# Turning count blocks on VectorE instead of TensorE, in a four-layer graph network

## The edit

VectorE reads a strip in place and turns it in squares of 32x32, in four pieces, one for each group of 32 columns of every block; each piece is stored by one DMA in rows of 3200 bytes. The turned squares do not make whole turned blocks: a piece holds 32 source nodes of all 25 tiles. The last layer therefore takes its nodes in groups that hold 32 rows of each of four tiles (the 25th tile, which has no partners, is loaded first, in pieces of 128 bytes). The rows of the other summand are moved into the same order by 16 DMAs, the output is stored in four parts for each group, and the addition of the old features goes from VectorE's last stage to GpSimd, with the bias, in the stage before.

```diff
-        counts = nc.dram_tensor("counts", [USED, P, STRIP], F32).ap()
+        counts = nc.dram_tensor("counts", [USED, P // SQ, P, USED * SQ], F32).ap()
...
+        GROUPS = [(FOURS, 0)] + [(q, a) for q in range(FOURS) for a in range(P // SQ)]
...
+                for b in range(4 if j is not None else 0):
+                    sp.wait_ge(counts_turned, j * 4 + b + 1)
+                    sp.dma_start(counts[STRIPS[j], b, :, :], turned_counts[b].rearrange("p h l -> p (h l)")
+                                 ).then_inc(unit_stored[b], 16)
...
                 if j is not None and 4 <= j + 2 < USED:
-                    sp.wait_ge(counts_turned, (j + 1) * QPT)
+                    sp.wait_ge(neighbours, k + 1)
                     load_strip(j + 2)
...
-            def load_nodes(h):
-                sp.dma_start(node_cols[h % 3], counts[h, :, :]).then_inc(node_in[h % 3], 16)
+            def load_nodes(i):
+                q, a = GROUPS[i]
+                for b in range(4):
+                    part = node_cols[i % 3][b * SQ:(b + 1) * SQ, :].rearrange("p (t l) -> p t l", l=P)
+                    if q < FOURS:
+                        sp.dma_start(part, counts[:, b, a * SQ:(a + 1) * SQ, q * P:(q + 1) * P].rearrange("t x e -> x t e")
+                                     ).then_inc(node_in[i % 3], 16)
+                    else:
+                        for last in range(4):
+                            rows = slice(last * SQ, (last + 1) * SQ)
+                            sp.dma_start(part[:, :, rows], counts[:, b, rows, q * P:].rearrange("t x e -> x t e")
+                                         ).then_inc(node_in[i % 3], 16)
...
+            sp.wait_ge(evacuated, 2 + 4 * NT)
+            for a in range(4):
+                for n in range(4):
+                    sp.dma_start(rest[n * SQ:(n + 1) * SQ, a:4 * FOURS:4, :],
+                                 aux[a * SQ:(a + 1) * SQ, n:4 * FOURS:4, :]).then_inc(rest_in, 16)
...
-                keep(2, L3P)(p)
+                for a in range(2):
+                    pool.wait_ge(staged, p * 2 + (L3P * NT + a + 1))
+                    pool.tensor_tensor(one(feat, p * 2 + a), stage[:, a, :], bias_bc[:, 7 * D:8 * D],
+                                       ALU.add).then_inc(kept, 1)
...
-            def turn_counts(q):
-                _, at, count = QUADS[q]
-                if q >= 2:
-                    pe.wait_ge(counts_out, q - 1)
-                for n in range(count):
-                    tr = pe.transpose(ps[:, 6 + q % 2, n * P:(n + 1) * P], strip_of(q // QPT)[:, at + n, :], ident[:])
-                tr.then_inc(counts_turned, 1)
...
+            def turn_counts(j):
+                if j >= 2:
+                    v.wait_ge(strip_in[j % 2], 16 * (j // 2))
+                for b in range(4):
+                    if j >= 1:
+                        v.wait_ge(unit_stored[b], 16 * j)
+                    v.transpose(turned_counts[b], strip_of(j)[:, :, b * SQ:(b + 1) * SQ]).then_inc(counts_turned, 1)
+
             mean_of, scale_of = negated_mean(0, pair_at), scale(0, pair_at)
             for t in range(NT + 2):
+                if strip_at(t) is not None:
+                    turn_counts(strip_at(t))
...
-                v.tensor_scalar(one(feat, h), one(aux, h), mv[:, h, 0:1], rstd[:, h:h + 1], ALU.subtract,
+                v.tensor_scalar(new_rows(h), rest_rows(h), mv[:, h, 0:1], rstd[:, h:h + 1], ALU.subtract,
                                 ALU.mult).then_inc(out_ready, 1)
```

More of the change, by code:

```diff
@@ L43 @@
 STRIP = USED * P
+SQ = 32
+FOURS = (USED - 1) // 4
 BLK = 32
@@ L210, in within @@
                 words *= n
-            flat = tensor[:] if len(tensor.shape) == 2 else tensor[:].rearrange("p t f -> p (t f)")
+            names = "tabc"[:len(tensor.shape) - 1]
+            flat = tensor[:].rearrange(f"p {' '.join(names)} -> p ({' '.join(names)})") if len(names) > 1 else tensor[:]
             flat = flat[0:shape[0], at:at + words]
@@ L280, in gnn_kernel @@
         done_at = stage_xT[0:1, 0:WINS].bitcast(I32)
-        turned_counts = mask[:].rearrange("p s g d -> p (s g d)").rearrange("p (b c) -> p b c", b=4)
+        turned_counts = [within(mask, 0, [P, USED, SQ]), within(mask, 4 * GRP * P // 4, [P, USED, SQ]),
+                         within(maskT, 0, [P, USED, SQ]), within(pairs, GRP * P, [P, USED, SQ])]
         early_strips = [within(aux, n * STRIP, [P, USED, P]) for n in range(2)]
@@ L321, in gnn_kernel @@
         strip_in = [sem(f"strip_in{n}") for n in range(2)]
-        quad_stored = [sem(f"quad_stored{n}") for n in range(4)]
+        unit_stored = [sem(f"unit_stored{n}") for n in range(4)]
+        rest_in = sem("rest_in")
         node_in = [sem(f"node_in{n}") for n in range(3)]
@@ L369, in gnn_kernel @@
         neighbours, taken = sem("neighbours"), sem("taken")
-        counts_turned, counts_out = sem("counts_turned"), sem("counts_out")
+        counts_turned = sem("counts_turned")
         nodes_summed, nodes_taken = sem("nodes_summed"), sem("nodes_taken")
@@ L401, in gnn_kernel @@
         TILES = [LAST, NT - 1] + STRIPS[1:]
-        QUADS = [(t, at, min(4, USED - at)) for t in STRIPS for at in range(0, USED, 4)]
-        QPT = len(QUADS) // USED
+        PARTS = [(at, min(4, USED - at)) for at in range(0, USED, 4)]
+        QPT = len(PARTS)
+        GROUPS = [(FOURS, 0)] + [(q, a) for q in range(FOURS) for a in range(P // SQ)]
         KEEP = 2
@@ L411, in node_tile, with rest_rows, new_rows @@
             return 2 * pair_at(at // 2) + at % 2
+        rest = feat
+        def rest_rows(i):
+            return aux[:, LAST, :] if i == 0 else rest[:, 4 * GROUPS[i][0] + GROUPS[i][1], :]
+        def new_rows(i):
+            return feat[:, LAST, :] if i == 0 else aux[:, 4 * GROUPS[i][0] + GROUPS[i][1], :]
         def strip_at(k):
@@ L488, in _ @@
                 j = strip_at(k)
[L489 to L499, removed]
+                if k == 0:
+                    sp.wait_ge(spread_known, 1)
+                    load_strip(2)
+                    load_strip(3)
+                for b in range(4 if j is not None else 0):
+                    sp.wait_ge(counts_turned, j * 4 + b + 1)
+                    sp.dma_start(counts[STRIPS[j], b, :, :], turned_counts[b].rearrange("p h l -> p (h l)")
+                                 ).then_inc(unit_stored[b], 16)
                 at_x = k - 2
@@ L520, in _ @@
             sp.wait_ge(rows_stored, 16)
+            sp.wait_ge(unit_stored[3], 16 * USED)
             load_dst(0)
@@ L534, in _ @@
             sp.dma_start(bias_bc, bias.partition_broadcast(P)).then_inc(in_x1, 16)
-            def load_nodes(h):
-                sp.dma_start(node_cols[h % 3], counts[h, :, :]).then_inc(node_in[h % 3], 16)
+            def load_nodes(i):
[10 more added lines that the diff above has]
+                                         ).then_inc(node_in[i % 3], 16)
             for n in range(4):
-                sp.wait_ge(quad_stored[n], 16 * ((len(QUADS) + 3 - n) // 4))
-            load_nodes(0)
+                sp.wait_ge(unit_stored[n], 16 * USED)
+            with nc.allow_non_contiguous_dma(reason="the counts of the last tile, 128 bytes each"):
+                load_nodes(0)
             with sp.Fori(0, NPAIR) as p:
@@ L550, in _, with store_out @@
             load_nodes(2)
[L552 to L555, removed]
-            late = 4
[L558 to L565, removed]
+            sp.wait_ge(evacuated, 2 + 4 * NT)
[3 more added lines that the diff above has]
+                                 aux[a * SQ:(a + 1) * SQ, n:4 * FOURS:4, :]).then_inc(rest_in, 16)
+            def store_out(i):
+                q, a = GROUPS[i]
+                sp.wait_ge(out_ready, i + 1)
+                if q == FOURS:
+                    sp.dma_start(out[LAST * P:N, :], new_rows(i)[0:TAIL, :]).then_inc(out_stored, 16)
+                    return
+                for n in range(4):
+                    row = (4 * q + n) * P + a * SQ
+                    sp.dma_start(out[row:row + SQ, :], new_rows(i)[n * SQ:(n + 1) * SQ, :]).then_inc(out_stored, 16)
+            late = 4
+            for i in range(3, USED):
+                sp.wait_ge(nodes_summed, i - 2)
+                load_nodes(i)
+                if i >= late:
+                    store_out(i - late)
+            for i in range(USED - late, USED):
+                store_out(i)
+            sp.wait_ge(out_stored, 16 * (4 * USED - 3))
         @block.gpsimd
@@ L635, in _ @@
                 pool.wait_ge(tile_stored[n], 32 * ((NT + 3 - n) // 4))
-            pool.wait_ge(counts_turned, USED * QPT)
+            pool.wait_ge(counts_turned, 4 * USED)
+            pool.wait_ge(neighbours, NT)
             pool.wait_ge(x1_stored, 16 * NPAIR)
@@ L759, in normalise_to_stage @@
                 return step
[L761 to L767, removed]
             def turned_tile_out(x_tile):
@@ L776, in _ @@
             for k in range(NT + 2):
[L777 to L789, removed]
```

(24 more changed lines are left out.)

## What the kernel has to compute

```python
edge_index = jnp.stack([src, dst])
x = _layernorm(x + _L0_gnn_ref(x, edge_index, L0_gnn_W, L0_gnn_b), axis=-1)          # normalised sum of neighbours
x = _layernorm(x + _L1_gnn_ref(x, src, dst, ...), axis=-1)                           # attention over the edges
x = _layernorm(x + _L2_gnn_ref(x, edge_index, L2_gnn_weight, ...), axis=-1)          # attention over heads
x = _layernorm(x + _L3_gnn_ref(x, L3_gnn_W1, L3_gnn_b1, L3_gnn_W2, L3_gnn_b2, edge_index), axis=-1)

def _L3_gnn_ref(x, W1, b1, W2, b2, edge_index):
    dst = edge_index[0]
    nbr = edge_index[1]
    n = x.shape[0]
    agg = jax.ops.segment_sum(x[nbr], dst, num_segments=n)
    cnt = jax.ops.segment_sum(jnp.ones((nbr.shape[0],), x.dtype), dst, num_segments=n)
    mean = agg / jnp.maximum(cnt, 1.0)[:, None]
    return x @ W1.T + b1 + mean @ W2.T + b2
```

## Baseline

| | before |
|---|---|
| median of three runs | 2147.63 us |
| the profiled execution, its span | 2147.66 us, 2145.9 us |
| TensorE (PE) busy | 1594.8 us, 74% |
| VectorE (DVE) busy | 1224.4 us, 57% |
| ScalarE (ACT) busy | 886.1 us, 41% |
| GpSimd (POOL) busy | 534.3 us, 25% |
| DMA | 337.13 MB, 157 GB/s over the span |
| strip stage (after its first strips) | 520 to 936 us |
| last stage | 1870 to 2146 us |

### Its profile

The page is one execution under the profiler, slowest core; times in us unless marked ns, Lnnn a source line. Parts: engine busy times, 40 slices in busy tenths (PEclk is TensorE's granted clock), DMA queues, the critical chain, the costliest instruction groups (busy, mean ns, idle before and its releaser), DMA issues.

```text
span 2145.9 us, 27983 instructions
## 1 busy us (share of the span) xinstructions
PE 1594.8 (74%) x6952; PEld 1160.2 (54%) x6952; DVE 1224.4 (57%) x3066; ACT 886.1 (41%) x2889; POOL 534.3 (25%) x582
## 2 busy tenths in 40 slices
PE   5845566569999999976787778787730703899998
PEld 3632222227878787844555556555510502788887
DVE  7567787883111111126999999999977704422222
ACT  1223565652323232310777667775747703500000
POOL 0010000000000000007777777777401363100000
PEclk8656776779999999986999998999875856999999
DMA  4001332324767676637777777777630120144442
GB/s 156 0 20 62 127 153 123 153 93 148 223 200 225 201 220 206 215 97 252 242 242 240 238 238 232 238 241 239 204 126 0 61 50 21 62 163 166 166 166 75
DMA packets 177707, 337.13 MB, mean 157 GB/s; under 512 B 19089, under 2 KB 122907, under 8 KB 168219
## 3 DMA queue, kind: packets, MB, share of 16 engines
q1 hardware_dynamic: 141867, 222.07, 30.8%
q0 software_dynamic: 35712, 113.55, 17.5%
HBM read 236.31 MB, written 99.66 MB: 157 GB/s over the span
## 4 chain that ended last, share of the span: by engine, by line
PE 51%; DVE 24%; issue 14%; ACT 5%; DVEq 2%; DMA 2%; POOL 1%; ACTq 1%; SPq 0%; POOLq 0%
PE ps L1130 13%; PE ps L1021 12%; DVE maskT L1378 5%; PE ps L1058 5%; DVE acc L1541 4%; PE ps L1069 3%; DVE mask L1366 3%; PE ps L1005 3%; PE ps L975 3%; PE ps L992 2%; PE ps L996 2%; PE ps L889 1%; ACT arena L806 1%; DVE pairs L1517 1%; POOL arena L643 1%
## 5 line engine op out<-in xcount | busy, mean ns | idle before, releaser
L643 POOL DMA_INDIRECT arena<-vq_table,srcT x416 | 421.6, 1014 | 169.1 <-issue 99.4
L806 ACT ACTIVATE arena<-arena 128x64 f32<-128x64 f32 x1664 | 398.5, 334 | 0.4
L1058 PE MATMUL ps<-aux,maskT 128*128 x832 | 252.4, 433 | 57.6 <-DVE maskT L1496 49.7
L1069 PE MATMUL ps<-arena,mask 128*128 128x260 f32 x832 | 254.2, 420 | 30.9 <-DVE acc L1541 20.3
L1021 PE MATMUL ps<-acc,arena 128*128 128x256 f32 x1150 | 274.2, 379 | 0.0
L1130 PE MATMUL ps<-acc,arena 128*128 128x257 f32 x1250 | 271.1, 380 | 0.5 <-DVEq L1749 0.5
L975 PE MATMUL ps<-maskT,mask 128*128 128x400 bf16 x600 | 177.7, 437 | 117.6 <-DVE maskT L1378 84.0
L1130 PEld LDWEIGHTS ps<-acc,arena 128*128 128x128 f32 x1250 | 237.4, 190 | 34.2 <-DVEq L1749 0.9
L1058 PEld LDWEIGHTS ps<-aux,maskT 128*128 128x128 f32 x832 | 169.0, 214 | 121.1 <-issue 97.7
L1021 PEld LDWEIGHTS ps<-acc,arena 128*128 128x128 f32 x1150 | 209.6, 190 | 44.7 <-issue 22.5
L766 ACT COPY mask<-ps 128x512 f32<-128x512 f32 (+1 forms) x175 | 94.0, 540 | 326.6 <-PE ps L1005 305.5
(11 more groups left out here) (327 smaller groups left out, 2027.4 us busy)
## 6 DMA issues: line engine op xcount, KB each, us to landing
arena<-counts SPq DMA_DIRECT2D x25, 1600.0 KB, 6.7
counts<-mask SPq DMA_DIRECT2D x150, 256.0 KB, 2.9
counts_t<-aux SPq DMA_DIRECT2D x23, 1600.0 KB, 5.2
arena<-counts_t SPq DMA_DIRECT2D x23, 1600.0 KB, 7.6
pairs<-dst_rows SPq DMA_DIRECT2D x104, 256.0 KB, 4.8
vq_table<-arena SPq DMA_DIRECT2D x26, 256.0 KB, 2.0
arena<-vq_table,srcT POOLq DMA_INDIRECT x416, 4.3
l_table<-acc SPq DMA_DIRECT2D x13, 264.0 KB, 2.2
```

Of the source, the lines that this page charges most:

```text
L643: pool.indirect_dma_start(out=slots[:, i % SLOTS, :], out_offset=None, in_=vq_table, in_offset=bass.IndirectOffsetOnAxis(ap=srcT[:, i:i + ...
L806: ins = nc.scalar.mul(rows, rows, slots[:, i % SLOTS, D + h:D + h + 1])
L1058: mm = pe.matmul(ps[:, q % 3, n * D:(n + 1) * D], maskT[:, s % 2 * QUAD + q % 2 * 2 + n, :], aux[:, bass.ds(tiles[q % 4 * 2 + n], 1), :].r ...
L1069: pe.matmul(ps[:, 3 + i % 3, 0:D + H], mask[:, i // GRP % 2, i % GRP, :], slots[:, i % SLOTS, 0:D + H], start=True, stop=True).then_inc(v_ ...
```

## Timing with the edit

Change in run time: -2.8%.

The changed kernel takes 2087.91 us (median of four runs, 2085.04 to 2089.2) where the kernel before took 2147.13 us on the same chip: a ratio of 0.9722, 95% interval 0.9705 to 0.9738. That is 59.2 us, or 2.8%, faster. The profiled execution took 2085.04 us with a span of 2083.5 us, 62.4 us less than the profiled span of before.

The account below looks back on a forecast made before the run. TensorE was taken to bound the kernel in both the strip stage and the last stage. 2147.6 - 67 for the turns + about 4 for refilling and odd waits = 2084 us, range 2073 to 2112.

Parts of the forecast that it names:

- TensorE's own time for the turns: Strip stage: TensorE's turned blocks cost 0.108 us each, 2.7 us a strip, and nothing else bounds that path.
- VectorE had the room: Strip stage: VectorE turns four pieces a strip at 1.0 us each; 7 us of work fits a period near 15.4 us.
- The loads kept up: Strip stage: about 3.7 MB a strip in 15.4 us, 240 GB/s against 202; loads should keep up, with little slack.
- all 625 turns come off the path: Strip stage, all 25 strips: removing TensorE's 625 turns saves some 67 us, nearly all of it off the end.
- moving the addition to GpSimd saves 0.5 us at the tail: Kernel's tail: giving the addition of the old features to GpSimd saves 0.5 us.
- refilling and odd waits: Whole kernel: an allowance of about 4 us added to the forecast time.
- The feared loads: Last stage: short-piece loads take 14 us instead of 6.7, TensorE waits 3 us per group; about 2190 us; slower 0.09.
- the reordering of the rows: Last stage: no new wait beyond one or two microseconds around moving the rows into the new order.

## Looking back

### Why the prediction was right, and where its sum was not

The forecast was 2084 us within 2073 to 2112, faster with a chance of 0.87; measured were 2087.91 us.

**The main cause is TensorE's own time for the turns.** The strip stage before was TensorE's without gaps (415.77 of 416.00 us busy), and 25 of its operations for each strip only turned counts. The prediction priced one at 0.108 us from two starts in the timeline and expected nothing else to bound the stage once they were gone. Both held: the 23 later strips went from 415.0 to 351.4 us, 63.6 us less, where 575 turns at that price are 62.1. With TensorE turning the blocks again, into PSUM that nobody reads, and all else of the change kept, they took 414.1 us and the kernel 2150.47 us. So the longer stores, the loads issued earlier and ScalarE's missing copies bring nothing by themselves. Whether the loads would have kept up without the longer stores was not tried.

**VectorE had the room.** Forecast were 1.0 us a turn and 7 us of work in a period of 15.4 us. Measured are 0.97 us a turn, started 0.9 us apart, and 149.01 us in 23 strips, 6.5 us in a period of 351.4 / 23 = 15.3 us. TensorE was busy for 355.00 of 355.00 us, so the layer norm that now waits behind the turns came in time. With the turns left out, the later strips took the same 351.4 us.

**The loads kept up** at 239 GB/s, where 240 were forecast; the DMA engines' share was 0.67, before 0.66.

**The step that failed: that all 625 turns come off the path.** The 50 of the first two strips did not. These strips went from 38.7 to 41.8 us instead of getting 5.4 us shorter. There TensorE isn't the limit: VectorE waits 6.2 us for the first strip's stores, which queue behind two loads of 1600 KB, and the first pair's layer norm waits with it. TensorE idles (28.35 of 38.00 us busy, before 33.27 of 38.00), and its granted clock, 1.00 over that stretch before, is 0.87 on average (behind 5.6 us of idleness it is 0.50, the lower of its two levels, from 501 to 505 us). With the turns left out the strips still took 42.5 us; with the stores issued ahead of the loads they took 37.2. That is 3.9 us more than the 33.3 that 38.7 less 5.4 would be. A second wait remains: TensorE idles 5.6 us, before 1.1, until VectorE takes the first strip's sum, which it now does only after turning that strip. With the turns left out this wait was 3.1 us, but TensorE's granted clock was lower in that execution, 0.84 over the two strips against 0.88, and its work took 2.8 us more.

**The second one: that moving the addition to GpSimd saves 0.5 us at the tail.** It costs. GpSimd takes 0.77 us for an addition of 256 columns where its copy took 0.40. VectorE doesn't wait for the additions, which end at least 3.7 us before it needs them, but its own operations that start beside one take longer (0.95 us where the same operation took 0.42 just before). So VectorE reads PSUM later, and TensorE waited 8.6 us for that in the products ahead of the last stage. The stretch grew from 62.9 to 67.5 us. With GpSimd copying again and the old features left out of the sum it took 62.3 us, VectorE was busy 37.03 us in it instead of 42.11, and the kernel took 2081.74 us. From the last product to the end of the span there are 8.2 us now, 7.9 before, so nothing came back there.

The Trainium skill, on the page "GPSIMD Engine Reference", section 4.1 Engine selection, gives additions of two tiles to VectorE, since GpSimd is about twice as slow on two inputs and near the line rate on one. The trace agrees: 0.77 against 0.42 us for VectorE's addition of 256 columns, and 0.40 us for the copy.

**The sum came out close partly by luck.** Four microseconds were set aside for refilling and odd waits. The first two strips alone missed their share by 8.5 us (5.4 expected, 3.1 lost) and the products ahead of the last stage lost 4.6. Against that, the stretches between the strips and those products were 6.2 us shorter in the profiled executions (868.4 to 862.2 us), which nobody had forecast. The part of it in the attention and the third layer, 4.1 us, shows in the run with TensorE's turns put back as well (831.0 us against 835.8), so it isn't their absence that brings it. What does stays open: executions of the changed kernel alone lie 4.2 us apart (2085.04 to 2089.2), and each of these stretches is read from a single one. The profiled execution is also 2.9 us below the median of its kernel.

**The feared loads fitted, with little room.** The fear was that short pieces would make the last stage's loads outlast TensorE's 10.8 us per group. They did not: the stage took 270.8 us before and after, and TensorE was busy 250.00 of 250.00 us. Nor did the reordering of the rows show as a wait of TensorE. But the DMA engines' share doubled from 0.45 to 0.90, about 9.8 of the 10.8 us of a group. By my estimate from this share, a tenth more DMA work there would have set the pace.

The Trainium skill, on the page "DMA: Bandwidth & Descriptors", section Specifications, names 512 bytes as the smallest transfer that runs at line rate. Taken alone that would have left these loads as cheap as the long ones, and the measurement differs: 166 GB/s at a share of 0.90, where whole rows moved 156 GB/s at 0.45.

### What to carry to other kernels

Work that only rearranges data, on the engine that is busy without a gap, is worth its full time when another engine has that much room in the same period; price it by the distance of starts in the timeline (0.108 us here), not by the length of one instruction (0.27 us). Count only the repetitions in the stretch that this engine limits: the first rounds of this pipeline waited for loads, stores and another engine. Side moves that ride along (here an addition given to GpSimd) need a sum of their own: here the additions lengthened VectorE's operations beside them, and TensorE waited for VectorE. A wait in the code is not yet a wait in the time: compare when the awaited work ended before naming it as the cause.

### What the runs showed of the hardware

Pieces of 512 bytes were dearer in the loads than in the stores. Loads of 512-byte pieces into 32 rows held the DMA engines 0.90 of the time for 166 GB/s, whole rows 0.45 for 156 GB/s: 1.9 times the time for a byte. In the strip stage the stores went from 512-byte pieces to rows of 3200 bytes, and the time for a byte, over all of the stage's traffic, fell only from 0.66 at 202 to 0.67 at 239 GB/s, by 14%. The stores are 1.6 of some 3.7 MB of a strip, so if all of the 14% is theirs, a byte in the short stores took about 1.4 times as long as in the long ones; that is an estimate. Whether the length of the piece or the 32 rows make the loads dear was not tried.

VectorE's operations took longer beside GpSimd's additions. An operation on 256 columns that started during one took 0.95 us, the same operation just before it 0.42. Over the products ahead of the last stage VectorE was busy 42.11 us beside additions and 37.03 us beside copies.

VectorE's turn of 32x32 squares is no slower for a column than its plain operations: turns of 800 columns start 0.9 us apart, additions of 256 columns 0.33.
